# Rows of the maxima by a ScalarE copy, a TensorE transposition and one VectorE operation on PSUM, instead of two VectorE operations in SBUF

## What was changed

The two operations of VectorE from SBUF to SBUF for each context, `max_head` and `max_rest`, are gone, and so is `max_join` (the second reduction of a row now starts from the first one's result). ScalarE copies the raw maxima twice into a tile of zeros (`max_spread`), TensorE transposes it, ScalarE makes the signed heads from PSUM (`max_heads`), and VectorE forms heads and rests in one operation that reads PSUM and the heads (`max_rows`). The assumed durations in `work_order` change along with it. The matmuls that keep TensorE busy read a 128x128 tile broadcast four times instead of a 128x512 one.

```diff
     for c, (g, h) in enumerate(CONTEXTS):
-        if h:
-            dve("max_join", c - NG, 0.08, ("maximum", LAST_MAX[c]))
-        last = ("max_join", c - NG) if h else ("maximum", LAST_MAX[c])
-        dve("max_head", c, 0.08, last, *if_(c >= 2, ("turn_max", c - 2)))
-        dve("max_rest", c, 0.08, ("max_head", c))
-        pe("turn_max", c, 0.12, ("max_rest", c), *if_(c == 0, ("q_rests", NC - 1)))
-        act("max_rows", c, 0.17, ("turn_max", c), *if_(c >= 2, ("max_placed", c - 2)))
+        act("max_spread", c, 0.35, ("maximum", LAST_MAX[c]), *if_(c >= 2, ("turn_max", c - 2)))
+        pe("turn_max", c, 0.25, ("max_spread", c), *if_(c == 0, ("q_rests", NC - 1)))
+        act("max_heads", c, 0.35, ("turn_max", c), *if_(c >= 2, ("max_rows", c - 2)))
+        dve("max_rows", c, 0.35, ("max_heads", c), *if_(c >= 2, ("max_placed", c - 2)))
         sp("max_placed", c, 0.45, 2.2, ("max_rows", c))
...
-                                           scalar=MASKED, op0=ALU.add, op1=ALU.max, accum_out=to)\
+                                           scalar=before if at else MASKED, op0=ALU.add, op1=ALU.max,
+                                           accum_out=to)\
...
-                    v.tensor_copy(diagonal(c, 0).bitcast(F32R), maxima_of(c)).then_inc(sem("max_head"), 1)
...
-                    v.tensor_tensor(diagonal(c, 1).bitcast(F32R), maxima_of(c), diagonal(c, 0), ALU.subtract)\
-                        .then_inc(sem("max_rest"), 1)
+                def max_rows(c):
+
+                    dve.wait_ge(sem("max_heads"), c + 1)
                     if c >= 2:
-                        dve.wait_ge(sem("turn_max"), c - 1)
-                    else:
-                        dve.wait_ge(sem("maxparts_cleared"), c + 1)
+                        dve.wait_ge(maxrows_in[c - 2], 16)
+                    v.scalar_tensor_tensor(maxrows[c % 2][:, :].bitcast(F32R), misc[0:MAX_ROWS, 0:HALF],
+                                           is_max_rest[0:MAX_ROWS], maxheads[c % 2][:, :], ALU.mult, ALU.subtract)\
+                        .then_inc(sem("max_rows"), 1)
...
-                def max_rows(c):
+                def max_spread(c):
+                    g, h = CONTEXTS[c]
+                    act.wait_ge(sem("maximum"), LAST_MAX[c] + 1)
...
+                    step = 2 * SHARE + 1
+                    for part in range(2):
+                        to = spread[c % 2][:, :, part * SHARE:part * SHARE + MAX_ROWS]
+                        to = to.rearrange("p t (a x) -> p t a x", a=HG // SHARE)[:, :, :, 0:(SHARE - 1) * step + 1:step]
+                        last = a.copy(to, rowmax[:, g, :, tiles_of(h)].rearrange("p (a b) t -> p t a b", b=SHARE))
+                    last.then_inc(sem("max_spread"), 1)
+
+                def max_heads(c):
                     act.wait_ge(sem("turn_max"), c + 1)
                     if c >= 2:
-                        act.wait_ge(maxrows_in[c - 2], 16)
-                    a.copy(maxrows[c % 2][:, :], misc[0:MAX_ROWS, 0:HALF]).then_inc(sem("max_rows"), 1)
+                        act.wait_ge(sem("max_rows"), c - 1)
+                    a.activation(maxheads[c % 2][:, :].bitcast(F32R), misc[0:MAX_ROWS, 0:HALF], ACT.Copy,
+                                 scale=max_sign[0:MAX_ROWS]).then_inc(sem("max_heads"), 1)
...
-                    t_.matmul(ps[:, 7, :], still[:, 0:P], still[:, :], start=True, stop=True)
+                    t_.matmul(ps[:, 7, :], still[:, :], still[:, :].unsqueeze(1).to_broadcast([P, BANK // P, P]), start=True, stop=True)
```

More of the change, by code:

```diff
@@ L339 @@
 MIX_COLS = 4 * D + D + 7
-LATER_COLS = W + BLOCK + NG * P + 4 * D + EXPERTS + 2
+LATER_COLS = W + BLOCK + NG * P + 4 * D + EXPERTS + 4
 def build_program(nc):
@@ L381, in build_program @@
         end = BLOCK + (NG + 4) * D
-        gate_s, is_rest, head_sign = (later[:, end + a:end + b] for a, b in
-                                      ((0, EXPERTS), (EXPERTS, EXPERTS + 1), (EXPERTS + 1, EXPERTS + 2)))
+        gate_s = later[:, end:end + EXPERTS]
+        is_rest, head_sign, is_max_rest, max_sign = (later[:, end + EXPERTS + n:end + EXPERTS + n + 1] for n in range(4))
         w_s = [sb("w1_s", [P, EXPERTS, HID]), sb("w2_s", [P, EXPERTS, HID])]
@@ L420, in build_program @@
         first_max = sb("first_max", [P, NG, HG, TH])
-        maxparts = [sb(f"maxparts{i}", [P, TH, 2 * MAX_ROWS]) for i in range(2)]
-        maxrows = [sb(f"maxrows{i}", [MAX_ROWS, HALF]) for i in range(2)]
+        spread = [sb(f"spread{i}", [P, TH, MAX_ROWS + SHARE]) for i in range(2)]
+        maxheads, maxrows = ([sb(f"{n}{i}", [MAX_ROWS, HALF]) for i in range(2)] for n in ("maxheads", "maxrows"))
         unread = [sb(f"unread{i}", [P, BANK], BF16) for i in range(2)]
@@ L439, in build_program @@
         table_seed = sb("table_seed", [P, 1])
-        still = sb("still", [P, BANK], BF16)
+        still = sb("still", [P, P], BF16)
         identb = sb("identb", [P, P], BF16)
@@ L643, in _ @@
                 v.memset(still[:, :].bitcast(F32), 0.0).then_inc(sem("warm_ready"), 1)
-                for some in maxparts:
-                    v.memset(some[:, :, :], 0.0).then_inc(sem("maxparts_cleared"), 1)
+                for some in spread:
+                    v.memset(some[:, :, :], 0.0).then_inc(sem("spread_cleared"), 1)
                 v.memset(hidden[:, 0:SEQ - W], 0.0).then_inc(sem("unmasked"), 1)
@@ L750, in maximum @@
                     whole = end == W * (t + 1)
-                    to = rowmax[:, g, i, t:t + 1] if whole else first_max[:, g, i, t - TH:t - TH + 1]
+                    before = first_max[:, g, i, t - TH:t - TH + 1] if t >= TH else None
+                    to = rowmax[:, g, i, t:t + 1] if whole else before
                     v.tensor_tensor_reduce(out=unread[n % 2][:, 0:end - at], in0=max_b[n % MAX_BANKS][:, 0:end - at],
                                            in1=hidden[:, SEQ - W * (t + 1) + at:SEQ - W * (t + 1) + end], scale=1.0,
-                                           scalar=MASKED, op0=ALU.add, op1=ALU.max, accum_out=to)\
+                                           scalar=before if at else MASKED, op0=ALU.add, op1=ALU.max,
+                                           accum_out=to)\
@@ L755, in maximum @@
                         .then_inc(sem("maximum"), 1)
[L757 to L770, removed]
@@ L772, in max_head @@
-                def max_head(c):
-                    if c >= NG:
-                        dve.wait_ge(sem("max_join"), c - NG + 1)
-                    else:
-                        dve.wait_ge(sem("maximum"), LAST_MAX[c] + 1)
-                    if c >= 2:
-                        dve.wait_ge(sem("turn_max"), c - 1)
-                    else:
-                        dve.wait_ge(sem("maxparts_cleared"), c + 1)
-                    v.tensor_copy(diagonal(c, 0).bitcast(F32R), maxima_of(c)).then_inc(sem("max_head"), 1)
@@ L783, in max_rest @@
-                def max_rest(c):
-                    dve.wait_ge(sem("max_head"), c + 1)
-                    v.tensor_tensor(diagonal(c, 1).bitcast(F32R), maxima_of(c), diagonal(c, 0), ALU.subtract)\
-                        .then_inc(sem("max_rest"), 1)
+                def max_rows(c):
+                    dve.wait_ge(sem("max_heads"), c + 1)
+                    if c >= 2:
+                        dve.wait_ge(maxrows_in[c - 2], 16)
+                    v.scalar_tensor_tensor(maxrows[c % 2][:, :].bitcast(F32R), misc[0:MAX_ROWS, 0:HALF],
+                                           is_max_rest[0:MAX_ROWS], maxheads[c % 2][:, :], ALU.mult, ALU.subtract)\
+                        .then_inc(sem("max_rows"), 1)
@@ L925, in _ @@
                          "x1_variance": x1_variance, "x1_normal": x1_normal, "q_rests": q_rests, "k_rests": k_rests, "mask_cast": mask_cast, "maximum": maximum,
-                         "max_join": max_join, "max_head": max_head, "max_rest": max_rest, "reciprocals": reciprocals,
+                         "max_rows": max_rows, "reciprocals": reciprocals,
                          "attended": attended, "z": z_sum, "z_stats": z_stats, "z_moments": z_moments,
@@ L1000, in w_heads @@
                     a.copy(w_head[which][:, some, :].bitcast(F32R), w_s[which][:, some, :]).then_inc(sem("w_heads"), 1)
-                def max_rows(c):
+                def max_spread(c):
+                    g, h = CONTEXTS[c]
+                    act.wait_ge(sem("maximum"), LAST_MAX[c] + 1)
+                    if c >= 2:
+                        act.wait_ge(sem("turn_max"), c - 1)
+                    else:
+                        act.wait_ge(sem("spread_cleared"), c + 1)
+                    step = 2 * SHARE + 1
[5 more added lines that the diff above has]
+                def max_heads(c):
                     act.wait_ge(sem("turn_max"), c + 1)
                     if c >= 2:
-                        act.wait_ge(maxrows_in[c - 2], 16)
-                    a.copy(maxrows[c % 2][:, :], misc[0:MAX_ROWS, 0:HALF]).then_inc(sem("max_rows"), 1)
```

(14 more changed lines are left out.)

## The program it belongs to

```python
h = layernorm(x, ln1_scale, ln1_shift)
q = (h @ wq).reshape(b, t, 16, 8)
k = (h @ wk).reshape(b, t, 16, 8)
v = (h @ wv).reshape(b, t, 16, 8)
scores = jnp.einsum('bqhd,bkhd->bhqk', q, k)
scores = jnp.where(mask, -jnp.inf, scores)
attn = jax.nn.softmax(scores / np.sqrt(8), axis=-1)   # subtracts each row's maximum
x = x + jnp.einsum('bhqk,bkhd->bqhd', attn, v).reshape(b, t, 128) @ wo + bo
x = x + moe_ff(layernorm(x, ln2_scale, ln2_shift))    # 8 experts, top 2
```

## Where the time went without the edit

| what | value |
|---|---|
| time, median of 3 runs | 185.11 us (184.99 to 185.51) |
| the profiled execution's time / its span | 185.01 us / 183.2 us |
| spans of the cores | 179.5 to 183.2 us |
| PE, DVE, ACT, POOL busy | 158.0, 126.6, 90.7, 58.0 us |
| mean granted clock of the cores | 0.944 to 0.960 |

### Its profile

One profiled execution on the slowest core, in us unless ns is written; L12 is line 12 of the kernel. 1 busy time (PEld: TensorE's weight loads), 2 busy tenths in 40 slices (PEclk: granted clock), 3 DMA queues, 4 the chain that ended last, 5 costly groups with the idle time before them and its releaser, 6 DMA issues.

```text
span 183.2 us, 3866 instructions; the slowest of 8 cores (179.5 to 183.2 us)
## 1 busy us (share of the span) xinstructions
PE 158.0 (86%) x1298; PEld 123.1 (67%) x1304; DVE 126.6 (69%) x437; ACT 90.7 (50%) x215; POOL 58.0 (32%) x88
## 2 busy tenths in 40 slices
PE   7999698699600799999999999999999977599993
PEld 2446487676200378788877878888797866499992
DVE  3936868498999996776988999894032146765553
ACT  0946299232000066657665784578578634423330
POOL 7979811169999100000001023113112233200000
PEclk9999999699955599999999999999999999969999
DMA  5679203432420010000000000000000000001000
GB/s 162 176 291 315 82 4 115 146 100 73 147 57 0 23 50 7 11 0 7 4 2 11 0 2 11 2 0 4 7 4 0 2 4 0 0 0 32 2 0 29
DMA packets 7395, 8.61 MB, mean 47 GB/s; under 512 B 848, under 2 KB 6736, under 8 KB 6992
## 3 DMA queue, kind: packets, MB, share of 16 engines
q1 hardware_dynamic: 7088, 7.34, 12.8%
q10 hardware_dynamic: 288, 1.02, 2.0%
HBM read 4.69 MB, written 0.26 MB: 27 GB/s over the span
## 4 chain that ended last, share of the span: by engine, by line
PE 79%; DVE 13%; issue 4%; ACT 1%; POOL 0%; DVEq 0%; POOLq 0%; ACTq 0%
PE ps L1294 14%; PE ps L1205 13%; PE ps L1172 11%; PE ps L1231 10%; PE ps L1316 7%; DVE maxparts L785 6%; PE ps L1077 5%; PE ps L1068 3%; PE ps L1134 3%; PE ps L1215 3%; DVE shared L719 1%; DVE unread L752 1%; PE ps L1189 1%; PE ps L1114 1%; PE ps L1107 1%
## 5 line engine op out<-in xcount | busy, mean ns | idle before, releaser
L752 DVE CUSTOM_DVE_ANT_0 unread<-ps,hidden_s 128x512 bf16<-128x512 f32 (+1 forms) x96 | 53.9, 597 | 11.7 <-PE ps L1172 11.6
L1013 ACT ACTIVATE probs<-ps 128x448 f32<-128x448 f32 (+2 forms) x96 | 44.5, 492 | 16.8 <-PE ps L1215 12.5
L1172 PE MATMUL ps<-kop,qop 128*128 128x512 f32 (+1 forms) x96 | 36.3, 441 | 3.2 <-issue 2.2
L1205 PE MATMUL ps<-qop,kop 128*128 128x256 f32 (+1 forms) x192 | 35.3, 286 | 0.0
L1205 PEld LDWEIGHTS ps<-qop,kop 128*128 128x128 f32 x192 | 29.7, 191 | 5.9 <-ACT probs L1013 2.2
L632 POOL TENSOR_TENSOR w_s<-shared 128x256 f32<-128x256 f32 x16 | 11.7, 731 | 43.4 <-DVE shared L901 36.2
L1172 PEld LDWEIGHTS ps<-kop,qop 128*128 128x128 f32 x96 | 17.5, 204 | 7.4 <-DVE rowmax L752 3.4
L1294 PE MATMUL ps<-h_head,w_head 128*128 128x256 f32 x64 | 20.3, 317 | 0.4
L1231 PE MATMUL ps<-probs,vop 128*32 128x256 f32 (+3 forms) x384 | 20.6, 332 | 0.0
L1316 PE MATMUL ps<-w_s 128*128 128x128 f32 x128 | 17.8, 283 | 1.2 <-DVE shared L810 1.0
L1294 PE MATMUL ps<-h_head,w_rest 128*128 128x256 f32 x64 | 18.5, 289 | 0.0
(11 more groups left out here) (129 smaller groups left out, 264.0 us busy)
## 6 DMA issues: line engine op xcount, KB each, us to landing
w_s<-w SPq DMA_DIRECT2D x3, 1024.0 KB, 7.5
kop<-kparts SPq DMA_DIRECT2D x12, 128.0 KB, 2.1
qop<-qparts SPq DMA_DIRECT2D x16, 64.0 KB, 2.1
hidden_s<-later_params ACTq DMA_DIRECT2D x1, 677.0 KB, 4.8
xs<-x SPq DMA_DIRECT2D x4, 128.0 KB, 3.3
mix_s<-mix_params ACTq DMA_DIRECT2D x1, 323.5 KB, 3.4
yo<-shared SPq DMA_DIRECT2D x4, 64.0 KB, 2.1
xyo<-shared SPq DMA_DIRECT2D x4, 64.0 KB, 2.1
```

Source lines behind the costliest of these rows:

```text
L752: v.tensor_tensor_reduce(out=unread[n % 2][:, 0:end - at], in0=max_b[n % MAX_BANKS][:, 0:end - at], in1=hidden[:, SEQ - W * (t + 1) + at:S ...
L1013: a.activation(probs_of(m)[:, i, 0:WIDTH[m]], exp_b[e % EXP_BANKS][:, 0:WIDTH[m]], ACT.Exp, scale=SCALE)\
L1172: t_.matmul(max_b[n % MAX_BANKS][:, 0:end - at], queries_of(g, i, slice(t * P, (t + 1) * P)), keys_of(g, i, slice(at, end)), start=True, s ...
L1205: last = t_.matmul(exp_b[e % EXP_BANKS][:, at:at + w], keys_of(g, i, slice(jj * P, (jj + 1) * P)), queries_of(g, i, slice(h * HALF + first ...
```

## Measured

Change in run time: -2.9%.

The changed kernel takes 180.31 us (median of 4 runs, 178.98 to 195.95 us) against 185.19 us before: a ratio of 0.9711, with a 95% interval from 0.9633 to 0.979. That is faster by 5 to 6 us, where 9 were forecast.

What follows compares the result with a forecast made beforehand. The prediction took VectorE, held by GpSimd while reducing the maxima, to bound the kernel where the change acts. It summed 185.1 - 8.8 - 0.5 + 0.5 + 0.1 - 0.3 = 176.1, predicting 176.0 us, range 173.7 to 178.6.

Steps and rivals of the forecast that it cites:

- The hold, and what ends it: VectorE's SBUF-to-SBUF operations on the maxima wait until GpSimd pauses; one reading PSUM does not: 11.5 us off VectorE's chain.
- The strongest way to end slower: New VectorE operation, with one operand and output in SBUF, still held by GpSimd: about 186 us; slower overall given 0.02.
- The start of the exponents: First exponents, waiting for the DMA of the maxima behind the q rows until 52.80, start near 56.2: 8.8 us earlier.
- The 0.5 us for more maxima ahead of them: Ahead of the first exponents: a few more maxima fit in, -0.5 us.
- The 0.3 us for the joins that go: On the chain of the maxima: four joins that go are worth about 0.3 us less.
- What starts earlier there ends earlier: From 63.5 us on TensorE is nearly full for 60 us, so the 8.8 us earlier start carries to the end.
- corrections that cancel to -0.2 us: Terms beside the earlier exponents: more maxima -0.5, TensorE clock +0.5, added ScalarE copies +0.1, joins gone -0.3 us.
- a term for the added operations: The 16 more small ScalarE copies lie mostly beside a full TensorE: +0.1 us.
- a gap in front of the first exponents: A TensorE gap of some 2 us there may lower its clock again: +0.5 us, an estimate.

## Review

### Why the prediction was wrong

**The hold, and what ends it: right.** In the kernel before, a tiny VectorE operation from SBUF to SBUF (128x8, a median of 0.18 us) took 11.70 us, beside sixteen subtractions that GpSimd ran back to back. The prediction read that as a wait for GpSimd, and said that an operation which reads PSUM would not wait. Its evidence for the second half was a VectorE operation on PSUM of 0.75 us, begun at 46.92; what ran beside it was not yet one of the sixteen but this one, on the same core of the kernel before:

```profile
46.95 1.27 POOL L615 TENSOR_TENSOR shared<-shared,hidden_s 64x512 f32<-64x512 f32 x1
```

Of the changed kernel's eight operations that write the rows of the maxima from PSUM, none took over 473 ns, the second of them in the middle of the sixteen subtractions. With GpSimd's subtractions postponed and nothing else changed, the kernel before took 175.86 us against 185.01. With the new operation's first tensor copied to SBUF, it took 11.73 us instead of 0.47, and the kernel 191.02 us. The strongest way to end slower, that the new operation would be held all the same, did not happen, and this last run is what it would have looked like. The Trainium skill says in "SBUF — State Buffer", section "Who interferes with whom", that VectorE shares a pair of SBUF ports with GpSimd, and that an instruction with two SBUF inputs contends with a GpSimd instruction that reads SBUF, while one with at most one SBUF input and outside the two-port modes doesn't. The trace agrees for the operation with two tensors: 11.73 us with both in SBUF, 0.47 us with one in PSUM. The same section of the Trainium skill says that copies and casts can enter the two-port modes when their operands meet the conditions, and so contend with a single input; the cast of the heads was held for 11.82 us on core 2 of the kernel before.

**The start of the exponents: right in kind, 2.7 us too small.** The forecast let the exponents (the second product of the attention) start 8.8 us earlier, because the DMA of the maxima has to wait in the queue behind those of the q rows. It did wait there: it started 0.04 us after them. But the q rows' DMAs left the queue at 50.87 and not at 52.80 (they took 2.59 us to issue instead of 3.65, and began 0.87 us earlier), and from the issue of the maxima to the exponents it took 2.6 us and not 3.4. On the core of the forecast, the exponents came 11.5 us earlier. The 0.5 us for more maxima ahead of them did not come about: TensorE's list has thirty sets of scores there in both kernels. The 0.3 us for the joins that go was not measured by itself.

**"What starts earlier there ends earlier": this is the step that failed.** From the first exponents on TensorE is nearly full, and the forecast let that stretch end as much earlier as it began, with corrections that cancel to -0.2 us. It grew from 117.6 to 122.0 us on the mean of the cores. The main cause is the order of the work: the change gives the scheduler in the program (`work_order`) other kinds of work with other assumed durations, and the list that comes out differs far from the place of the change, up to the last microseconds. With the old order put back and every new operation kept, the kernel takes 175.68 us instead of 179.46 (the middle one of 178.98, 179.46 and 181.16). With the new order given to the kernel before and none of the new operations, it takes 190.7 us instead of 185.01. So the measured outcome is a sum of two: the hold that is gone is worth about 9.3 us (185.01 to 175.68, new operations included), and the new order takes 3.8 us of it back; on the kernel before the same order cost 5.7 us. The forecast had a term for the added operations and none for the order, though the diff shows the changed durations. Part of the cost is read from TensorE: behind the last exponents core 0 waits seven times for 5.30 us in sum where the old order has four waits of 3.68 us, and eight matmuls of 1.05 us moved into the last stage, which is full. The other part came with the clock, below.

**That the forecast of 176.0 us lies by the 175.7 us of the old order** is in part luck: there too the exponents started earlier than it assumed (11 us earlier on the mean of the cores, not 8.8). What comes out is later than that by 1.6 us: 0.6 us from the longer stretch behind them, 0.4 us because the slowest core lies farther from the mean, and 0.6 us by which the profiled execution (175.10 us) was quicker than the median.

**The clock: a term too small at the forecast's place, and none for a second place.** The forecast had 0.5 us for a gap in front of the first exponents. All eight cores of the changed kernel waited there, for 1.58 to 2.33 us. On five of them the clock then was at half for 3.4 us, and these took 84.0 to 84.1 us to the last contexts' matmuls, where the three at the full clock took 82.5: 1.5 us. The gap alone does not decide it: with the old order put back all eight cores waited 1.35 to 2.84 us there, and none fell. The dearer place is near the end. Core 1 of the changed kernel, and then core 0, in the same stretch (window, length, busy PE, PEld, DVE, ACT, POOL, clock, DMA share, GB/s):

```profile
141.30:155.00 13.70, 10.75 (x47) 9.75 (x46) 7.34 (x29) 3.47 (x7) 4.34 (x6) 0.50 0.00 0
```

```profile
141.30:155.00 13.70, 10.05 (x77) 9.05 (x77) 9.69 (x40) 5.10 (x11) 4.20 (x6) 1.00 0.00 0
```

Core 1 did 47 matmuls in it at half the full clock (1.2 GHz), core 0 did 77 at 2.4 GHz; the same eight matmuls took 2.05 us on the one and 1.13 on the other. Core 1 needed 125.5 us from its first exponents to its end, core 0 needed 120.1, and as the time is that of the slowest core, it is core 1 that counts. Near the end, the longest stretch at half the clock on any core was 13.7, 10.2 and 13.7 us in the profiled executions of the three kernels in the new order, and 3.4, 3.4 and 6.8 us in those of the three in the old. In the 4.5 us ahead of its fall core 1 had waited three times, for 0.60, 0.65 and 0.61 us; but core 0 had the same waits and kept the full clock. That the waits bring the clock down was not tested by itself, and what picks the core is open. Without any such stretch the new order still costs 3.7 us: 120.1 us on core 0 of the changed kernel, against 116.4 on the quickest core with the old order put back.

### What to carry to other kernels

A tiny VectorE operation that takes microseconds is waiting: look at what GpSimd does until the moment when it ends, and give the operation a PSUM operand or GpSimd another time (one added wait on GpSimd brought 175.86 us here, as much as the rewritten chain in the old order). Where a program derives a static order from assumed durations, an edit of a few of them reorders everything: compare the order of the whole kernel before putting a price on the change, and test the order and the operations apart, each with the other held fixed.

### What was not expected of the hardware

- The hold lasts for a run of GpSimd's instructions, not for one. The subtractions take 0.72 us each, and VectorE's operation got in only at the end of the run of sixteen: 11.70 us in the kernel before, 9.06 us where it came 1.9 us into the run, 11.73 us for the one with rows from SBUF. On 19 of the 24 cores of the three profiled executions with the hold it ended within 0.3 us of the last subtraction; on the other five it ended 0.6 to 0.7 us, about one subtraction, before the last one did. In "SBUF — State Buffer", section "Who interferes with whom", the Trainium skill describes the pair as an exclusive lock held for the whole instruction; the measured wait spans up to sixteen of them.
- The DMAs of the q rows, four of 64 KB, took 3.65 us to issue in the kernel before and 2.59 us in the changed one, with the same shapes. No run here shows why.
